# Laying out the adjacency stream in 8192-byte, 256-byte aligned rows, independent of the blocks it is used in

## The chip, the cores and the metric

The kernel runs on the 8 NeuronCores of one Trainium2 chip. The cores share no data: each has its own 1250 of the 10000 output rows. The metric is the device time of the slowest core, in microseconds (us).

## What is computed

```python
h = item_feat @ W_item.T + b_item            # 10000 x 128
b = user_feat @ W_user.T + b_user            # user_feat is x
x = layernorm(x + relu(adj @ h + b))         # adj is 10000 x 10000, fp32
```

Nearly all of the work is `adj @ h`. A core reads its 1250 rows of adj once (50 MB in fp32), and all of item_feat (5 MB).

## The kernel before

On each core adj is held transposed: the 10000 items lie on the partitions in 79 blocks (78 of 128 items and a rest of 16), and a block has 1250 columns, one for each output row. Blocks form groups of four (`GROUPS`: the rest, a group of two, then 19 groups of four). For blocks of the body (groups 0 to 16) a unit is one block with all 1250 columns. For the tail (the last four groups, 16 blocks) the 1250 columns are cut into three ranges of 498, 496 and 256 (`RANGES`), all 16 blocks of a range come before the next range, and a unit is two blocks of one range: 996, 992 or 512 words for each partition. So two of the three output ranges can be finished while the rest still runs.

What happens to a unit:

- SyncE (SP, in the rows SPq) loads adj^T into the SBUF buffer `raw`, a ring of 20000 words for each partition, 16 blocks long. A load is a chunk: two blocks (10000 bytes for each partition) in groups 2 to 13, one block (5000 bytes) in groups 14 to 16, and one unit (3984, 3968 or 2048 bytes) in the tail. A chunk waits until VectorE is done with the units that lay in its place, and with the chunk eight before it (`LOADS = 8`).
- ScalarE (ACT) rounds the unit to float32r: `adj_hi<-raw` in `split`, line 412.
- VectorE (DVE) forms the remainder `adj_lo = raw - adj_hi`, line 470, which also frees the place in `raw` (`lo_ready`).
- TensorE (PE) adds three products into the accumulators, `adj_hi*h_lo`, `adj_hi*h_hi` and `adj_lo*h_hi`: nine matmuls for a block of the body, six for a unit of the tail, line 344.

Beside this, `h` is made group by group from `items` (line 323 on TensorE), four groups ahead of its use. When a range is complete, VectorE adds the bias and the residual (`residual`, writes `y`, line 478), TensorE centres the rows (`centre_rows`, writes `ps_y`), ScalarE makes sums of squares and the standard deviation (`spread`, lines 418 and 423), and VectorE scales (`normalise`, lines 486 and 491). For ranges 0 and 1 these steps stand between later units in each engine's program, at a fixed unit: `spread(0)` comes after the fourth unit of range 1, `spread(1)` after the last unit of range 2. Range 2 has its steps at the very end. All orders are written out by hand, and each engine runs its own in order. Each chunk's row for a partition follows the last one in DRAM without a gap. Because the first chunk is 80000 bytes long, all later chunks begin 128 bytes past a multiple of 256, and the rows inside them begin at any multiple of 16 (10000-byte rows) or 8 (5000-byte rows).

## Time and profile before

| what | value |
|---|---|
| runs | 186.36, 186.70, 187.09 us; median 186.7 us |
| profiled execution | span 186.1 us on the slowest core (core 2); all cores 184.3 to 186.1 us |
| busy, share of the span | PE 92%, PE weight loads 77%, VectorE 76%, ScalarE 60% |
| DMA | 56.75 MB, mean 305 GB/s over the span |
| chain that ended last | DMA 59%, PE 21%, VectorE 11%, ScalarE 6% |

The time of the profiled execution is its span, 186.1 us, from the first to the last instruction of the slowest core; the fastest of the three timed runs is 0.3 us above it and the median 0.6 us above it. Matmuls are pipelined, so a high PE share does not say that PE works at its peak; the weight loads (PEld) show its pace better. A load's "time to landing" runs from the issue to the semaphore and includes its wait behind earlier loads.

### The profile page before, as it was taken

Reading aid. Unit: us, or ns where it says so; the run is one execution under the profiler, and the core shown is the slowest. Engines: PE = TensorE matmul, PEld = TensorE weight load, DVE = VectorE, ACT = ScalarE, POOL = GpSimd, SP = SyncE. Lnnn points to the kernel's source line nnn. Section 1 sums busy time; section 2 is a strip of 40 time slices with the busy share of each in tenths; the row PEclk is TensorE's granted clock in tenths of the full one; section 3 lists DMA queues with packets and bytes.
Section 4 is the critical chain, followed back from the end, with each engine's and each line's share of the span. In section 5 each row is a group of like instructions: output and inputs, shape, how many; then the busy total and the mean of one; then the engine's idle time right before and its main releaser. Section 6 shows DMA issues by size and latency. Waiting matters only on the chain.

```text
span 186.1 us, 2431 instructions; the slowest of 8 cores (184.3 to 186.1 us)
## 1 busy us (share of the span) xinstructions
PE 170.5 (92%) x903; PEld 142.9 (77%) x903; DVE 141.9 (76%) x145; ACT 112.5 (60%) x135; POOL 1.1 (1%) x8
## 2 busy tenths in 40 slices
PE   7508999999999999999999989999999999999961
PEld 2408878888888888888878868888888776777951
DVE  0262776897978978898599868898988877979941
ACT  3131696666646754776566567767676757689441
POOL 2000000000000000000000000000000000000000
PEclk9855889999999999999999999999999999999995
DMA  5999999999999999999999999999999999998702
GB/s 96 279 314 335 342 329 317 345 331 340 328 341 315 338 361 325 324 333 341 329 340 334 334 333 336 322 329 335 331 332 321 339 326 327 340 326 254 190 5 83
DMA packets 12163, 56.75 MB, mean 305 GB/s; under 512 B 1286, under 2 KB 2664, under 8 KB 9080
## 3 DMA queue, kind: packets, MB, share of 16 engines
q1 hardware_dynamic: 12152, 56.60, 92.3%
q8 instruction: 7, 0.11, 0.3%
q14 instruction: 4, 0.03, 0.0%
HBM read 55.96 MB, written 0.64 MB: 304 GB/s over the span
## 4 chain that ended last, share of the span: by engine, by line
DMA 59%; PE 21%; DVE 11%; ACT 6%; SPq 1%; issue 1%; ACTq 0%
DMA raw<-adj_t 53%; PE acc L344 15%; DVE adj_lo L470 9%; DMA items<-item_t 6%; PE ps_h L323 5%; ACT adj_hi L412 3%; ACT squares L418 1%; PE acc L356 1%; DVE o L491 1%; SPq L266 1%; ACT std L423 1%; PE ps_y L365 0%; DVE h_sum L454 0%; DVE rstd L486 0%; SPq L279 0%
## 5 line engine op out<-in xcount | busy, mean ns | idle before, releaser
L470 DVE TENSOR_TENSOR adj_lo<-raw,adj_hi 128x1250 fp32r<-128x1250 f32 (+4 forms) x87 | 113.8, 1337 | 17.3 <-ACT adj_hi L412 16.9
L412 ACT CAST adj_hi<-raw 128x1250 fp32r<-128x1250 f32 (+4 forms) x87 | 96.2, 1140 | 46.7 <-DMA raw<-adj_t 46.5
L344 PE MATMUL acc<-adj_hi,h_lo 128*128 128x496 f32 (+3 forms) x237 | 61.7, 363 | 1.3 <-ACT adj_hi L412 1.1
L344 PE MATMUL acc<-adj_lo,h_hi 128*128 128x496 f32 (+3 forms) x237 | 61.3, 362 | 0.1
L344 PE MATMUL acc<-adj_hi,h_hi 128*128 128x496 f32 (+3 forms) x237 | 59.7, 355 | 0.0
L344 PEld LDWEIGHTS acc<-adj_lo,h_hi 128*128 128x128 f32 (+1 forms) x237 | 39.6, 191 | 9.4 <-DVE adj_lo L470 4.0
L344 PEld LDWEIGHTS acc<-adj_hi,h_lo 128*128 128x128 f32 (+1 forms) x237 | 39.9, 192 | 8.0 <-issue 2.7
L344 PEld LDWEIGHTS acc<-adj_hi,h_hi 128*128 128x128 f32 (+1 forms) x237 | 40.2, 191 | 6.0
L323 PE MATMUL ps_h<-item_side,items 128*128 128x128 f32 (+1 forms) x158 | 23.4, 297 | 7.2 <-DMA items<-item_t 7.2
L323 PEld LDWEIGHTS ps_h<-item_side,items 128*128 128x128 f32 (+1 forms) x158 | 21.4, 208 | 9.4 <-DMA items<-item_t 5.5
L454 DVE TENSOR_TENSOR h_sum<-ps_h,item_side 128x512 f32<-128x512 f32 (+2 forms) x21 | 13.8, 655 | 17.3 <-PE ps_h L323 17.3
L401 ACT CAST h_hi<-h_sum 128x512 fp32r<-128x512 f32 (+2 forms) x21 | 12.4, 592 | 20.8 <-DVE h_sum L454 20.8
L462 DVE TENSOR_TENSOR h_lo<-h_sum,h_hi 128x512 fp32r<-128x512 f32 (+2 forms) x21 | 13.8, 655 | 2.9 <-ACT h_hi L401 2.9
L372 PE MATMUL ps_y<-warm 128*128 128x512 bf16 x8 | 3.5, 625 | 1.2 <-DVE warm L494 1.2
L365 PE MATMUL ps_y<-centre,y 128*128 128x128 f32 (+2 forms) x20 | 2.9, 281 | 1.9 <-DVE y L478 1.9
L365 PEld LDWEIGHTS ps_y<-centre,y 128*128 128x128 f32 (+2 forms) x20 | 2.4, 188 | 2.5 <-issue 2.5
L418 ACT ACTIVATE squares<-ps_y 128x128 f32<-128x128 f32 (+2 forms) x10 | 2.6, 274 | 2.3 <-PE ps_y L365 2.3
L372 PEld LDWEIGHTS ps_y<-warm 128*128 128x128 bf16 x8 | 1.0, 142 | 2.8 <-issue 1.6
L486 DVE RECIPROCAL rstd<-std 128x3 f32<-128x3 f32 (+3 forms) x5 | 0.6, 158 | 3.1 <-ACT std L423 3.1
L356 PE MATMUL acc<-user_side,w_user_res 128*128 128x498 f32 (+2 forms) x6 | 2.3, 512 | 0.0
L478 DVE SCALAR_TENSOR_TENSOR y<-acc,user_side 128x498 f32<-128x498 f32 (+2 forms) x3 | 1.9, 647 | 0.3 <-PE acc L344 0.3
L418 ACT ACTIVATION_READ_ACCUMULATOR squares<-ps_y 128x1 f32 (+2 forms) x10 | 2.0, 202 | 0.0
(16 smaller groups left out, 7.8 us busy)
## 6 DMA issues: line engine op xcount, KB each, us to landing
raw<-adj_t SPq DMA_DIRECT2D x24, 1250.0 KB, 24.5
raw<-adj_t SPq DMA_DIRECT2D x14, 625.0 KB, 14.0
items<-item_t SPq DMA_DIRECT2D x8, 512.0 KB, 21.1
raw<-adj_t SPq DMA_DIRECT2D x8, 498.0 KB, 11.7
raw<-adj_t SPq DMA_DIRECT2D x8, 496.0 KB, 9.6
raw<-adj_t SPq DMA_DIRECT2D x8, 256.0 KB, 6.0
user_side<-user_consts SPq DMA_DIRECT2D x1, 689.5 KB, 8.9
items<-item_t SPq DMA_DIRECT2D x2, 256.0 KB, 12.3
```

The costliest lines, as they stand in the source:

```text
L323: last = nc.tensor.matmul(ps_h[g % 2][0:parts, b, :], items[:, i % ITEM_SLOTS, at:at + parts], w_item_t, start=True, stop=True)
L344: last = nc.tensor.matmul(acc[s][:, 0:rows], weights[0:unit.parts, h_slot, unit.b0 + b, :], moving[0:unit.parts, at:at + rows], start=not ...
L356: nc.tensor.matmul(acc[s][:, 0:rows], w_user_res[:, :], x_t[:, first:first + rows], start=False, stop=False)
L365: last = nc.tensor.matmul(ps_y[s][0:n, q // P, :], y[:, at:at + n], centre[:, :], start=True, stop=True)
L372: nc.tensor.matmul(ps_y[0][:, :, :], warm[:, 0:P], warm[:, :], start=True, stop=True)
L401: nc.scalar.copy(h_hi[0:parts, g % H_SLOTS, 0:blocks, :], h_sum[0:parts, g % H_SUM_SLOTS, 0:blocks, :]).then_inc(h_hi_ready, 1)
L412: nc.scalar.copy(split_of(adj_hi, u), raw_of(unit)).then_inc(hi_ready, 1)
L418: last = nc.scalar.activation(squares[0:n, q // P, :], ps_y[s][0:n, q // P, :], ACT.Square, accum_out=sum_sq[0:n, s, q // P:q // P + 1])
L454: nc.vector.tensor_tensor(h_sum[0:parts, g % H_SUM_SLOTS, 0:blocks, :], ps_h[g % 2][0:parts, 0:blocks, :], bias, ALU.add).then_inc(h_sum_r ...
L462: nc.vector.tensor_tensor(h_lo[0:parts, g % H_SLOTS, 0:blocks, :], h_sum[0:parts, g % H_SUM_SLOTS, 0:blocks, :], h_hi[0:parts, g % H_SLOTS ...
L470: nc.vector.tensor_tensor(split_of(adj_lo, u), raw_of(UNITS[u]), split_of(adj_hi, u).bitcast(FP32), ALU.subtract).then_inc(lo_ready, 1)
L478: nc.vector.scalar_tensor_tensor(out=y[:, first:first + rows], in0=acc[s][:, 0:rows], scalar=b_user_col, in1=x_t[:, first:first + rows], o ...
```

## The change

The loads of adj^T no longer follow the blocks. Units get fixed places in `raw`, which is filled in laps of 16 blocks (20000 words); within a lap the loads are cut every 2048 words for each partition (8192 bytes), wherever a unit ends. The host lays every chunk out so that each partition's row begins at a multiple of 64 words (256 bytes), with padding that is not loaded. A unit that a border crosses needs two loads; ScalarE waits for a load at the first unit that touches it. In the tail, ranges 0 and 1 are cut into three loads of 2048 words and one of 1824 or 1792, range 2 into 1024, 1024, 1024, 512 and 512. A load waits for the last unit that lay in its place, and 16 loads may be in flight.

```diff
-CHUNK_BLOCKS = 2
-ONE_BEFORE = 2
-ONE_FROM = 14
+LINE = 64
+LAP_BLOCKS = 16
+LAP = LAP_BLOCKS * ROWS
+PIECE = 2048
 BODY_UNIT = 1
 TAIL_UNIT = 2
-Chunk = namedtuple("Chunk", "group b0 blocks first_row rows parts words at")
-Unit = namedtuple("Unit", "chunk group b0 blocks first_row rows parts words")
-def lay_out():
...
-    return chunks, units
+Chunk = namedtuple("Chunk", "lap at words parts pitch dram")
+Unit = namedtuple("Unit", "lap at group b0 blocks first_row rows parts words")
+def lay_out_units():
+    units, lap, at = [], 0, 0
+    def place(g, b0, blocks, first, rows):
+        nonlocal lap, at
+        words = blocks * rows
+        if at + words > LAP:
+            lap, at = lap + 1, 0
+        units.append(Unit(lap, at, g, b0, blocks, first, rows, GROUPS[g][2], words))
+        at += words
+    units.append(Unit(0, LAP - ROWS, 0, 0, 1, 0, ROWS, REST, ROWS))
+    for g in range(1, BODY):
+        for b in range(0, GROUPS[g][1], BODY_UNIT):
+            if lap == 0 and at + ROWS > LAP - ROWS:
+                lap, at = 1, 0
+            place(g, b, BODY_UNIT, 0, ROWS)
+    lap, at = lap + 1, 0
+    for first, rows in RANGES:
+        for g in range(BODY, len(GROUPS)):
+            for b in range(0, GROUPS[g][1], TAIL_UNIT):
+                place(g, b, TAIL_UNIT, first, rows)
+    return units
+UNITS = lay_out_units()
+LAPS = UNITS[-1].lap + 1
+TAIL_LAP = LAPS - 1
+def cut(at, end, sizes):
+    cuts = []
+    while at < end:
+        size = min(sizes[min(len(cuts), len(sizes) - 1)], end - at)
+        if end - at - size < PIECE // 4:
+            size = min(end - at, PIECE + PIECE // 4) if len(cuts) >= len(sizes) - 1 else size
+        cuts.append((at, size))
+        at += size
+    return cuts
+def lay_out_chunks():
+    chunks, dram = [], 0
+    def add(lap, at, words, parts):
+        nonlocal dram
+        pitch = -(-words // LINE) * LINE
+        chunks.append(Chunk(lap, at, words, parts, pitch, dram))
+        dram += parts * pitch
+    add(0, UNITS[0].at, ROWS, REST)
+    for lap in range(LAPS):
+        end = max(u.at + u.words for u in UNITS[1:] if u.lap == lap)
+        if lap == 0:
+            cuts = cut(0, end, [1280, 1280, PIECE])
+        elif lap < TAIL_LAP:
+            cuts = cut(0, end, [PIECE])
+        else:
+            cuts, at = [], 0
+            for s, (_, rows) in enumerate(RANGES):
+                n = rows * TAIL_GROUPS * GROUP_BLOCKS
+                last = s == len(RANGES) - 1
+                cuts += cut(at, at + n, [1024, 1024, 1024, 512, 512] if last else [PIECE])
+                at += n
+        for at, words in cuts:
+            add(lap, at, words, P)
+    return chunks, dram
+CHUNKS, ADJ_WORDS = lay_out_chunks()
+def shares(a, b):
+    return a.at < b.at + b.words and b.at < a.at + a.words
+CHUNKS_OF_UNIT = [[c for c, chunk in enumerate(CHUNKS) if chunk.lap == u.lap and shares(chunk, u)] for u in UNITS]
+FIRST_UNIT_OF_CHUNK = [min(u for u in range(len(UNITS)) if c in CHUNKS_OF_UNIT[u]) for c in range(len(CHUNKS))]
+RAW_BEFORE = [max([u for u, unit in enumerate(UNITS) if unit.lap < chunk.lap and shares(chunk, unit)], default=-1)
+              for chunk in CHUNKS]
+GROUP_OF_CHUNK = [UNITS[u].group for u in FIRST_UNIT_OF_CHUNK]
...
-RAW_WORDS = 20000
 SPLIT_WORDS = 7500
-RAW_AT, RAW_BEFORE = ring([c.words for c in CHUNKS], RAW_WORDS)
 SPLIT_AT, SPLIT_BEFORE = ring([u.words for u in UNITS], SPLIT_WORDS)
-LOADS = 8
+LOADS = 16
...
-        raw = sb("raw", [P, RAW_WORDS])
+        raw = sb("raw", [P, LAP])
...
-            at = RAW_AT[unit.chunk] + (unit.b0 - CHUNKS[unit.chunk].b0) * unit.rows
-            return raw[0:unit.parts, at:at + unit.words]
+            return raw[0:unit.parts, unit.at:unit.at + unit.words]
...
-                before = max(RAW_BEFORE[c], c - LOADS)
+                before = max(RAW_BEFORE[c], FIRST_UNIT_OF_CHUNK[c - LOADS] if c >= LOADS else -1)
                 if before >= 0:
-                    sp.wait_ge(lo_ready, LAST_UNIT_OF_CHUNK[before] + 1)
-                src = adj_t[chunk.at:chunk.at + chunk.parts * chunk.words]
-                sp.dma_start(raw[0:chunk.parts, RAW_AT[c]:RAW_AT[c] + chunk.words],
-                             src.rearrange("(p w) -> p w", p=chunk.parts)).then_inc(raw_loaded[c % LOADS], 16)
+                    sp.wait_ge(lo_ready, before + 1)
+                src = adj_t[chunk.dram:chunk.dram + chunk.parts * chunk.pitch].rearrange("(p w) -> p w", p=chunk.parts)
+                sp.dma_start(raw[0:chunk.parts, chunk.at:chunk.at + chunk.words], src[:, 0:chunk.words]
+                             ).then_inc(raw_loaded[c % LOADS], 16)
...
-                while loaded < len(ITEM_PIECES) and ITEM_PIECES[loaded][0] <= CHUNKS[c].group + H_AHEAD and c > ITEMS_AFTER:
+                while loaded < len(ITEM_PIECES) and ITEM_PIECES[loaded][0] <= GROUP_OF_CHUNK[c] + H_AHEAD and c > ITEMS_AFTER:
...
-                unit = UNITS[u]
-                act.wait_ge(raw_loaded[unit.chunk % LOADS], 16 * (unit.chunk // LOADS + 1))
+                for c in CHUNKS_OF_UNIT[u]:
+                    if FIRST_UNIT_OF_CHUNK[c] == u:
+                        act.wait_ge(raw_loaded[c % LOADS], 16 * (c // LOADS + 1))
                 if SPLIT_BEFORE[u] >= 0:
                     act.wait_ge(unit_used, SPLIT_BEFORE[u] + 1)
-                nc.scalar.copy(split_of(adj_hi, u), raw_of(unit)).then_inc(hi_ready, 1)
+                nc.scalar.copy(split_of(adj_hi, u), raw_of(UNITS[u])).then_inc(hi_ready, 1)
```


Both programs use 87 units of the same sizes in the same order; there are 63 loads of adj before and 53 after. The input's host layout (`lay_out_adj`) follows the same tables.

The first place is SyncE's own program from the last item loads to the last load of adj, the kernel before first (`items<-item_t` is a piece of item_feat, `x8` means eight alike):

```order
L254 DMA items<-item_t 128x1024 [waits h_product]
L266 DMA raw<-adj_t 128x1250 [waits lo_ready] x8
L254 DMA items<-item_t 128x512 [waits h_product]
L266 DMA raw<-adj_t 128x1250 [waits lo_ready] x4
L266 DMA raw<-adj_t 128x996 [waits lo_ready] x8
L266 DMA raw<-adj_t 128x992 [waits lo_ready] x8
L266 DMA raw<-adj_t 128x512 [waits lo_ready] x8
L286 DMA out<-o 128x3x128 [waits o_ready]
```


and the changed kernel from the last loads of lap 3 on:

```order
L323 DMA items<-item_t 128x512 [waits h_product]
L335 DMA raw<-adj_t 128x2048 [waits lo_ready]
L335 DMA raw<-adj_t 128x2366 [waits lo_ready]
L335 DMA raw<-adj_t 128x2048 [waits lo_ready] x3
L335 DMA raw<-adj_t 128x1824 [waits lo_ready]
L335 DMA raw<-adj_t 128x2048 [waits lo_ready] x3
L335 DMA raw<-adj_t 128x1792 [waits lo_ready]
L335 DMA raw<-adj_t 128x1024 [waits lo_ready] x3
L335 DMA raw<-adj_t 128x512 [waits lo_ready] x2
L355 DMA out<-o 128x3x128 [waits o_ready]
L359 DMA out<-o 114x128
```


The tail has 13 loads instead of 24, its borders inside ranges 0 and 1 fall into units, and each still waits for VectorE (`lo_ready`), now for a unit of the lap before and never for a unit of the tail.

The second place is ScalarE's program in range 1, with `spread(0)` in its middle, the kernel before:

```order
L412 CAST adj_hi<-raw 128x992 [waits unit_used,raw_loaded7]
L412 CAST adj_hi<-raw 128x992 [waits unit_used,raw_loaded0]
L412 CAST adj_hi<-raw 128x992 [waits unit_used,raw_loaded1]
L412 CAST adj_hi<-raw 128x992 [waits unit_used,raw_loaded2]
L418 ACTIVATE squares,sum_sq<-ps_y 128x128 [waits y_centred]
L418 ACTIVATE squares,sum_sq<-ps_y 128x128 x2
L418 ACTIVATE squares,sum_sq<-ps_y 114x128
L423 ACTIVATE std<-sum_sq,eps_col 128x3 [waits sum_sq_ready]
L423 ACTIVATE std<-sum_sq,eps_col 114x1
L412 CAST adj_hi<-raw 128x992 [waits unit_used,raw_loaded3]
```


and the changed kernel:

```order
L481 CAST adj_hi<-raw 128x992 [waits unit_used,raw_loaded12]
L481 CAST adj_hi<-raw 128x992 [waits unit_used]
L481 CAST adj_hi<-raw 128x992 [waits unit_used,raw_loaded13]
L481 CAST adj_hi<-raw 128x992 [waits unit_used]
L487 ACTIVATE squares,sum_sq<-ps_y 128x128 [waits y_centred]
L487 ACTIVATE squares,sum_sq<-ps_y 128x128 x2
L487 ACTIVATE squares,sum_sq<-ps_y 114x128
L492 ACTIVATE std<-sum_sq,eps_col 128x3 [waits sum_sq_ready]
L492 ACTIVATE std<-sum_sq,eps_col 114x1
L481 CAST adj_hi<-raw 128x992 [waits unit_used,raw_loaded14]
L481 CAST adj_hi<-raw 128x992 [waits unit_used]
```


The casts and their places are the same. Before, each has a load of its own to wait for; now the first of two waits for a load of 2048 words, and the second goes ahead with no wait for a load.

## Rows read from the trace of the kernel before

**Rows 1.** Page, part 2: DMA busy tenths and GB/s by slice.

```profile
DMA  5999999999999999999999999999999999998702
GB/s 96 279 314 335 342 329 317 345 331 340 328 341 315 338 361 325 324 333 341 329 340 334 334 333 336 322 329 335 331 332 321 339 326 327 340 326 254 190 5 83
```

**Rows 2.** Page, part 3: the load queue and HBM traffic.

```profile
q1 hardware_dynamic: 12152, 56.60, 92.3%
...
HBM read 55.96 MB, written 0.64 MB: 304 GB/s over the span
```

**Rows 3.** Page, part 4: the chain that ended last, by line.

```profile
DMA raw<-adj_t 53%; PE acc L344 15%; DVE adj_lo L470 9%; DMA items<-item_t 6%; PE ps_h L323 5%; ACT adj_hi L412 3%; ACT squares L418 1%; PE acc L356 1%; DVE o L491 1%; SPq L266 1%; ACT std L423 1%; PE ps_y L365 0%; DVE h_sum L454 0%; DVE rstd L486 0%; SPq L279 0%
```

**Rows 4.** Waits of the whole span: us in total, times, longest.

```profile
ACT adj_hi L412 <- DMA raw<-adj_t: 46.5, 44, 2.8
...
PEld acc L344 <- DVE adj_lo L470: 4.0, 13, 0.4
```

**Rows 5.** Page, part 6: issues, count, KB each, median us to landing.

```profile
raw<-adj_t SPq DMA_DIRECT2D x24, 1250.0 KB, 24.5
raw<-adj_t SPq DMA_DIRECT2D x14, 625.0 KB, 14.0
items<-item_t SPq DMA_DIRECT2D x8, 512.0 KB, 21.1
...
raw<-adj_t SPq DMA_DIRECT2D x8, 496.0 KB, 9.6
raw<-adj_t SPq DMA_DIRECT2D x8, 256.0 KB, 6.0
```

**Rows 6.** Core 2: window, us, busy by PE, PEld, DVE, ACT, POOL, clock, DMA share, GB/s.

```profile
60.00:124.00 64.00, 63.06 (x348) 54.28 (x347) 53.50 (x48) 40.73 (x39) 0.00 (x0) 1.00 0.99 334
124.00:138.00 14.00, 14.00 (x83) 12.43 (x82) 12.44 (x11) 9.72 (x9) 0.00 (x0) 1.00 0.99 332
138.00:151.00 13.00, 12.96 (x67) 10.45 (x66) 11.56 (x11) 8.64 (x9) 0.00 (x0) 1.00 0.98 330
151.00:164.00 13.00, 12.84 (x57) 9.48 (x57) 10.41 (x10) 8.53 (x9) 0.00 (x0) 1.00 0.99 331
...
172.00:178.00 6.00, 6.00 (x49) 5.86 (x48) 4.46 (x8) 2.29 (x5) 0.00 (x0) 1.00 0.59 155
```

**Rows 7.** Timeline of ScalarE and TensorE, 161 to 168 us.

```profile
161.67 1.02 ACT L412 CAST adj_hi<-raw 128x992 fp32r<-128x992 f32 x1 [0.74 <-DMA raw<-adj_t]
...
163.48 1.03 ACT L412 CAST adj_hi<-raw 128x992 fp32r<-128x992 f32 x1 [0.80 <-DMA raw<-adj_t]
...
164.41 0.27 ACT L418 ACTIVATE squares<-ps_y 128x128 f32<-128x128 f32 x1
...
165.96 6.81 ACT L412 CAST adj_hi<-raw 128x992 fp32r<-128x992 f32 x9
...
167.11 0.69 PE L344 MATMUL acc<-adj_hi,h_lo 128*128 128x496 f32 x2 [0.24 <-ACT adj_hi L412]
```

**Rows 8.** Timeline of the end, 177 to 181 us.

```profile
177.72 0.62 ACT L412 CAST adj_hi<-raw 128x512 fp32r<-128x512 f32 x1 [2.77 <-DMA raw<-adj_t]
...
179.20 0.43 PE L344 MATMUL acc<-adj_lo,h_hi 128*128 128x256 f32 x2
...
180.86 0.48 DVE L478 SCALAR_TENSOR_TENSOR y<-acc,user_side 128x256 f32<-128x256 f32 x1
```

**Rows 9.** The chain that ended last, in order: start us, us, what.

```profile
28.63 0.89 PE ps_h L323 x8
29.52 6.86 PE acc L344 x36
...
45.01 6.87 PE acc L344 x36
...
171.54 6.16 DMA raw<-adj_t
...
180.94 0.40 DVE y L478
```

31 lines of the change are left out of this document (10 added, 21 removed).

## The prediction, made before the changed kernel was run

> **What bounds the kernel now.** I read the slices first. The DMA engines are busy in 9 tenths or more of every slice from the second to the 36th, and the rate barely moves: from the fourth slice on it stays between 315 and 361 GB/s, mostly near 333 [rows 1]. The load queue carries 56.60 MB [rows 2]. Next the chain that ended last: loads of adj^T make up 53% of it, TensorE's accumulation 15% [rows 3]. The waits agree: ScalarE's cast waits 46.5 us for loads, in 44 pieces, while TensorE's weight loads wait only 4.0 us for VectorE [rows 4]. And the loads do not wait for a place to go: a load of two blocks lands 24.5 us after its issue [rows 5], and at 334 GB/s eight of them (10.24 MB) take 30.7 us, so the queue is deep. The stages say how the rate depends on the row length: 334 GB/s with 10000-byte rows, 332 with 5000, 330 and 331 with 3984 and 3968 [rows 6]. So the kernel is bound by its stream of loads, at a rate that more loads in flight can't raise, because the engines are already at a DMA share of 0.98 to 0.99.
>
> The end is bound otherwise. From 163.48 us, where ScalarE last waits for a load that TensorE needs at once, the order is: cast of unit 4 of range 1 (counting as the first, second and so on of its range, this is the fifth) at 165.96 behind `spread(0)`, TensorE from 167.11 [rows 7], then TensorE without a gap until its last accumulation ends at 179.63 [rows 8]. The last load is issued at 171.54 and lands at 177.70 [rows 9]; its cast is followed by `spread(1)` and `normalise(1)`, so that `y` of range 2 starts only at 180.86, 1.2 us after TensorE is ready [rows 8]. In that stretch the DMA share is 0.59 [rows 6]: each load of 256 KB waits for the unit eight before it.
>
> **The change, part by part.**
>
> *Row length and alignment.* Both readings of the stage rows can be costed. From 334 GB/s at 10000 bytes to 330.5 at about 3980 (a ratio of 1.0106), a fixed loss of w bytes for each row gives w x (1/3980 - 1.0106/10000) = 0.0106, so w = 71 bytes [rows 6]. That is 0.7% of a 10000-byte row, 1.4% of a 5000-byte row and 1.8% of a 3980-byte row. If w comes from rows that begin off a 256-byte line, the change removes it all: 121 us x 0.7% + 14 x 1.4% + 25.5 x 1.8% = 0.85 + 0.20 + 0.46 = 1.5 us by 163.5 us. If w is a cost of each row, aligned or not, an 8192-byte row loses 0.87%: the body loses 0.2 us, the two later stages gain 0.07 + 0.24, in sum 0.1 us of gain. No stage of this trace shows a long stretch of aligned rows, so these are the two ends, 0.1 and 1.5 us. I take 1.5, since a row's start is the plainest thing that costs the same in a long and in a short row and that a load of one piece for each partition has.
>
> The rows above fix w at 71 bytes. The Trainium skill, DMA: Bandwidth & Descriptors, section "How a descriptor splits into AXI transactions", says that a transaction must start on a 256-byte line and that what is fetched ahead of an unaligned start is thrown away. Here starts lie at any multiple of 16, on average 120 bytes past a line, so by the page the loss would be 1.2%, 2.4% and 3.0% and the gain 2.6 us; the trace shows a smaller slope than that.
>
> *Borders that ignore the blocks.* In the body a chunk of 2048 words replaces one of 2500, while ScalarE's backlog absorbs such steps; at nothing, and at most the difference in words, 452 x 512 bytes at 334 GB/s, 0.7 us, if the backlog is gone. In range 1 the price is on the path. There each unit of 992 words has had its own load; now units 2 and 3 share one that ends 128 words past unit 3. Their casts waited until 161.67 and 163.48 [rows 7]. At an unchanged rate both start no earlier than 163.5 + 0.2 = 163.7. Two casts of 1.03 us end at 165.7. `spread(0)` takes the 1.45 us from the end of the cast before it (164.51) to 165.96. So unit 4 is cast at 167.2 instead of 165.96: 1.2 us late (its own load is there by 166.9: 2048 words more, 3.1 us). From this unit on TensorE has no gap in the kernel before, so its end moves by the same 1.2 us, from 179.63 to 180.8.
>
> *Sixteen loads in flight and no wait for a unit of the tail.* After the load that landed at 163.48, 8064 words are left, 4.13 MB, or 12.4 us at 334 GB/s: the last lands at 175.8 instead of 177.7. `spread(1)` and `normalise(1)` then end 1.9 us earlier, ahead of TensorE, and `y` of range 2 no longer waits for them but for TensorE: at 180.8 instead of 180.86. The 1.2 us lost above are the 1.2 us won here. What follows `y` (5.2 us to the end of the span) stays.
>
> *The start.* The two first chunks of 1280 words instead of 1250 add 31 KB ahead of the items that TensorE waits for, 0.1 us, and TensorE's early delay is made up while the stream is the bound. Two waits for loads in one unit, where a border crosses it, cost only the later load.
>
> The sum: -1.5 (rate) +1.2 (paired units) -1.2 (the end) +0.1 = -1.4 us on a span of 186.1, that is 184.7. The span is 0.6 us below the median of the runs, so 185.3 us in their terms; I say 185.2.
>
> **The rivals.**
>
> *B: the rate rises by far more.* The cap near 334 may be what unaligned traffic allows, not what the memory allows: single slices reach 345 and 361 GB/s [rows 1]. At 345 the loads up to 163.5 us save 160 x (1 - 334/345) = 5.1 us: a span of 181.0. Beyond it TensorE binds. Group 4 ends at 51.88; twelve groups of 0.89 + 6.86 us, sixteen blocks of the tail at a quarter of 6.86 each, two times eight centring matmuls (as long as the eight of `ps_h`, 0.89 us each time, an estimate) and the 5.2 us of the end make 51.9 + 93.0 + 27.4 + 1.8 + 5.2 = 179.3 [rows 9]. So B gives 179.9 to 181.7 in terms of the runs. Against it: three row lengths, all the same within 1.2%. The Trainium skill, HBM Reference, section "Specifications (TRN2)", gives an effective 358 GB/s for a core; by that the time would be TensorE's 179.9.
>
> *C: the rate stays.* The loss belongs to the row, or w is noise between windows. Then -0.1 +0.1 leaves a span of 186.1, or 186.7. For it: the spread between slices is larger than the effect I build on.
>
> *D, slower: the rate falls because all rows now begin at multiples of 8192 bytes.* The DMA engines read different partitions' rows at the same time. With 10000-byte rows their addresses differ in the low bits, with 8192 they agree, and if they meet in the same part of the memory they queue there. The nearest slow row is 315 GB/s, the lowest full slice [rows 1]: 6% less would be 9.6 us more. A fall of 1% to 3% gives +1.6 to +4.8 us, 188.3 to 191.5. It decides from a fall of 0.6% (1 us over 160). Against it: the item loads have 4096-byte rows, and slices in which they take part are no slower [rows 1, 5]. [...]
>
> **How the numbers follow.** A (forecast, 184.2 to 186.2) 0.43; B 0.17; C (186.2 to 187.3) 0.25; D 0.15. Below 0.5% (0.9 us) this kernel's runs can't be told from no change. Faster: nearly all of A up to 185.8, 0.36, and B, together 0.53. Same: the rest of A and most of C, 0.29. Slower: D and a little of C, 0.18. The range reaches into B and D: 180.8 to 188.6; A's own range is narrower.
>
> **What would show it.** In the new trace: GB/s in 60 to 124 us of 336 to 337 in place of 334 (B: 345 or more; C: 334; D: under 332). Casts in range 1 in pairs, the second without a wait; TensorE's last accumulation near 179.3; the last load landed near 174.5, with a DMA share of 0.9 until then; `y` of range 2 right behind TensorE, not behind `normalise(1)`. I am wrong if aligned rows change the rate in either direction by more than 1%, or if the slowest engine's share of a deep queue lands late although the bytes flow.

## The result, and the profile after

| kernel | median of runs, us | range, us |
|---|---|---|
| before | 186.71 (14 runs) | 185.90 to 187.38 |
| changed | 186.03 (14 runs) | 185.41 to 186.67 |

The ratio is 0.9963, with a 95% interval of 0.9945 to 0.998: the change gives 0.7 us, 0.4%. The forecast was 185.2 us, 1.5 us less than before; the gain was less than half of that. Ratios, here and below, leave out the few executions in the slower state (one die at a lower clock, or over 1.5% above the fastest of the same kernel); the medians beside them are over all runs.

One number of the base has to be corrected first. In every run shown here, of every kernel, the time is 1.73 to 1.86 us above the span of the longest core. The profiled execution of the changed kernel has a span of 184.2 us and a time of 185.99. The one of the kernel before, span 186.1, was by that an execution of some 187.9 us, 1.2 us above its own median; its own time is not on record, so this is an estimate. Reading the two spans side by side (186.1 and 184.2) would show a gain of 1.9 us that is mostly not there. A second execution of the old program, with eight unused semaphores (below, `e1_idle_semaphores`), took 186.99 us with a longest span of 185.2; where I compare traces I use both.

The page of the changed kernel: the DMA slices, the traffic, the chain by line, and the costliest load group (count, KB, median us to landing).

```profile
DMA  5999999999999999999999999999999999999110
GB/s 128 274 303 350 352 327 340 365 322 347 343 347 338 337 344 335 346 304 331 322 336 337 352 328 345 348 337 342 349 331 348 339 336 342 342 322 298 49 55 28
...
HBM read 55.96 MB, written 0.64 MB: 307 GB/s over the span
...
PE acc L413 47%; DMA raw<-adj_t 29%; PE ps_h L392 7%; DMA items<-item_t 7%; DVE adj_lo L539 2%; ACT adj_hi L481 1%; PE ps_y L434 1%; PE acc L425 1%; SPq L335 1%; DVE h_sum L523 0%; ACT squares L487 0%; DVE y L547 0%; SPq L348 0%; DVE o L560 0%; SPq L323 0%
...
raw<-adj_t SPq DMA_DIRECT2D x39, 1024.0 KB, 23.5
```

The loads are the same 56 MB. They fall from 53% of the chain to 29%, and TensorE's accumulation rises from 15% to 47% [rows 3]. The last three slices are nearly empty, where before only the last two were [rows 1]. The stages of core 2, columns as in [rows 6]:

```profile
60.00:124.00 64.00, 63.25 (x350) 54.22 (x349) 53.27 (x47) 40.10 (x39) 0.00 (x0) 1.00 1.00 336
124.00:138.00 14.00, 12.96 (x73) 10.85 (x72) 11.25 (x10) 10.03 (x10) 0.00 (x0) 1.00 1.00 341
138.00:151.00 13.00, 13.00 (x72) 11.38 (x71) 11.78 (x12) 8.82 (x10) 0.00 (x0) 1.00 1.00 343
151.00:164.00 13.00, 13.00 (x64) 10.94 (x63) 11.02 (x11) 8.87 (x13) 0.00 (x0) 1.00 0.99 337
...
172.00:178.00 6.00, 6.00 (x53) 5.96 (x52) 5.30 (x12) 3.97 (x15) 0.00 (x0) 1.00 0.03 10
```

Against 334, 332, 330 and 331 GB/s [rows 6] this core's stream is faster in every stage. One core and one execution are not enough to read a rate, though. The mean of the eight cores, in GB/s:

| us | before | before, `e1` | `e4` (old order, rows on lines) | changed |
|---|---|---|---|---|
| 20 to 60 | 332 | 334 | 339 | 342 |
| 60 to 124 | 335 | 336 | 335 | 337 |
| 124 to 151 | 330 | 333 | 334 | 342 |
| 151 to 164 | 334 | 331 | 326 | 331 |

So the stream gained 3% in two stages, almost nothing in the longest one and nothing in the last. From 172 us on core 2's loads have nothing left to do (share 0.03, where 0.59 stood). And in 124 to 138 its TensorE is busy for only 12.96 of 14 us, where it was busy throughout. The waits (us, times, longest) and the chain of core 2 in order of time say where:

```profile
ACT adj_hi L481 <- DMA raw<-adj_t: 46.1, 36, 2.3
...
PEld acc L413 <- DVE adj_lo L539: 3.0, 10, 0.3
...
PE acc L413 <- ACT adj_hi L481: 1.7, 2, 1.0
```

```profile
98.57 28.49 DMA raw<-adj_t
127.08 1.24 ACT adj_hi L481
128.33 0.14 issue
128.46 1.39 PE acc L413 x6
...
142.79 19.14 PE acc L413 x90
161.93 0.89 PE ps_y L434 x8
162.81 10.87 PE acc L413 x54
173.68 0.89 PE ps_y L434 x8
174.56 4.28 PE acc L413 x36
178.86 0.50 DVE y L547
```

The last load on the chain lands at 127.06 us. After it there is only TensorE, without a gap, for 50.4 us. That holds on every core: on seven of them the last load of the chain lands between 124.1 and 127.1, and on core 0 no load of adj is on the chain at all. Before, it landed at 176.4 to 177.7 us on four cores (2, 3, 4 and 6), at 145 to 164 on three, and at 103 on one. In `e1` it landed between 175.8 and 176.8 us on six cores. So the change did move the bound: from the stream to TensorE's queue, for the last 50 us. And the unit that starts this queue came late. ScalarE's casts at that place, first before, then changed (core 2):

```profile
118.97 2.38 ACT L412 CAST adj_hi<-raw 128x1250 fp32r<-128x1250 f32 x2 [1.24 <-DMA raw<-adj_t]
122.61 1.24 ACT L412 CAST adj_hi<-raw 128x1250 fp32r<-128x1250 f32 x1 [0.74 <-DMA raw<-adj_t]
124.67 1.24 ACT L412 CAST adj_hi<-raw 128x1250 fp32r<-128x1250 f32 x1 [0.82 <-DMA raw<-adj_t]
```

```profile
119.29 2.38 ACT L481 CAST adj_hi<-raw 128x1250 fp32r<-128x1250 f32 x2 [1.95 <-DMA raw<-adj_t]
123.82 1.24 ACT L481 CAST adj_hi<-raw 128x1250 fp32r<-128x1250 f32 x1 [1.63 <-DMA raw<-adj_t]
127.08 2.37 ACT L481 CAST adj_hi<-raw 128x1250 fp32r<-128x1250 f32 x2 [2.03 <-DMA raw<-adj_t]
```

The unit cast at 124.67 and 127.08 is number 52 (the rest is 0, the tail begins with 63). It lies at words 5000 to 6250 of its lap. The borders are at 6144 and 8192, so it waits for 1942 words that it does not use, 0.99 MB or 2.9 us at 341 GB/s. Before, groups from the 14th on were loaded block by block, with no such words. The same unit over all cores, with others around it (median start of the cast over the 8 cores, from each core's timeline, and the last three lines of TensorE and VectorE), us:

| place | before | before, `e1` | changed | `e4` |
|---|---|---|---|---|
| unit 43 | 107.39 | 107.23 | 105.72 | 106.37 |
| unit 49 | 118.86 | 118.67 | 117.33 | 117.16 |
| unit 52 | 124.60 | 124.31 | 125.57 | 122.86 |
| unit 62, last of the body | 144.78 | 144.44 | 143.61 | 143.66 |
| unit 74, fourth of range 1 | 163.42 | 162.54 | 161.42 | 162.19 |
| unit 86, the last | 176.47 | 175.81 | 172.51 | 174.82 |
| TensorE: last `ps_h` of the body | 139.68 | 139.93 | 140.23 | 139.14 |
| TensorE: first centring | 161.81 | 161.20 | 160.59 | 160.50 |
| `y` of range 2 | 179.87 | 179.31 | 177.80 | 178.42 |

Up to unit 49 the stream is 1.3 to 1.5 us ahead of before. At unit 52 it is 1.0 to 1.3 us behind, and TensorE reaches its last `ps_h` 0.3 to 0.5 us later than before. From there it takes 37.6 us to `y` of range 2, without a gap, where it took 39.4 to 40.2 us: in the old order TensorE's weight loads waited for `adj_lo` in this stretch, 1.2 to 3.2 us on every core, and in some cores `y` waited for `normalise(1)` as well. The last cast is 3.3 to 4.0 us earlier than before, of which TensorE can use only as much as it used to wait.

The columns come from executions of different rounds. Two measures within one execution don't depend on that. The first is the step from the cast of unit 49 to that of unit 52 (median over the cores): 5.7, 5.8 and 5.7 us in before, `e1` and `e4`, and 7.8, 7.9 and 7.8 us in the changed kernel, `e2` and `e5`, which have the same borders. The second is how long TensorE takes for group 14 (units 51 to 54), from one `ps_h` to the next. On core 2, before and then changed:

```profile
124.20 1.05 PE L323 MATMUL ps_h<-item_side,items 128*128 128x128 f32 x8
131.95 1.05 PE L323 MATMUL ps_h<-item_side,items 128*128 128x128 f32 x8
```

```profile
124.45 1.05 PE L392 MATMUL ps_h<-item_side,items 128*128 128x128 f32 x8
133.99 1.05 PE L392 MATMUL ps_h<-item_side,items 128*128 128x128 f32 x8
```

That is 7.75 us with nothing to wait for, and 9.53 us. The eight cores of the changed kernel take 7.83, 10.30, 9.53, 8.55, 8.92, 9.48, 8.95 and 8.48 us (cores 0 to 7, median 8.9); the medians of before, `e1` and `e4` are 7.8, 7.75 and 7.75. So the waits for units 51 and 52, each of which a border crosses now, cost TensorE 0.1 to 2.5 us, 1.8 us on the slowest core.

The end of core 2, TensorE and VectorE:

```profile
178.43 0.39 PE L413 MATMUL acc<-adj_lo,h_hi 128*128 128x256 f32 x2
178.86 0.48 DVE L547 SCALAR_TENSOR_TENSOR y<-acc,user_side 128x256 f32<-128x256 f32 x1 [1.30 <-PE acc L413]
```

As forecast, `y` now waits for TensorE and no longer for `normalise(1)`; it does so on all eight cores, where before it did on cores 0, 1, 5 and 7 only, and in `e1` on cores 4 and 6 only.

### The profile page after: what moved, and what is told of

Same layout as the page of the kernel before. It is cut to its first block, busy times and chain, and to the rows that moved or that the text cites. A ratio compares the mean times of both kernels' runs of the same rounds, so it can differ in the third digit from the quotient of the medians.

```text
span 184.2 us, 2388 instructions; the slowest of 8 cores (181.9 to 184.2 us)
## 1 busy us (share of the span) xinstructions
PE 169.0 (92%) x903; PEld 142.9 (78%) x903; DVE 141.2 (77%) x145; ACT 111.6 (61%) x135; POOL 1.1 (1%) x8
## 4 chain that ended last, share of the span: by engine, by line
PE 56%; DMA 36%; DVE 3%; ACT 2%; SPq 1%; issue 1%
PE acc L413 47%; DMA raw<-adj_t 29%; PE ps_h L392 7%; DMA items<-item_t 7%; DVE adj_lo L539 2%; ACT adj_hi L481 1%; PE ps_y L434 1%; PE acc L425 1%; SPq L335 1%; DVE h_sum L523 0%; ACT squares L487 0%; DVE y L547 0%; SPq L348 0%; DVE o L560 0%; SPq L323 0%
## 5 line engine op out<-in xcount | busy, mean ns | idle before, releaser
L413 PE MATMUL acc<-adj_lo,h_hi 128*128 128x496 f32 (+3 forms) x237 | 60.3, 357 | 0.1
L392 PE MATMUL ps_h<-item_side,items 128*128 128x128 f32 (+1 forms) x158 | 24.2, 305 | 7.5 <-DMA items<-item_t 7.5
L392 PEld LDWEIGHTS ps_h<-item_side,items 128*128 128x128 f32 (+1 forms) x158 | 22.1, 215 | 9.8 <-DMA items<-item_t 6.5
```

The lines of the kernel that those rows point to most:

```text
L392: last = nc.tensor.matmul(ps_h[g % 2][0:parts, b, :], items[:, i % ITEM_SLOTS, at:at + parts], w_item_t, start=True, stop=True)
L413: last = nc.tensor.matmul(acc[s][:, 0:rows], weights[0:unit.parts, h_slot, unit.b0 + b, :], moving[0:unit.parts, at:at + rows], start=not ...
```

## The experiments

Ratios are to the kernel before, run on the same chip in the same rounds, with 95% intervals. That kernel itself took 186.7 to 190.7 us in different rounds, so ratios of different rounds compare only roughly; where it matters I say so. `e1` to `e4` share rounds, as do `e5` to `e8`, then `e9`, `e11`, `e12` and `e13`, then the four `f`, then the two `g`.

### Alignment and row length

**Every row off the line**, each row 16 bytes further than the last (`e3_rows_off_line`).

```diff
-        pitch = -(-words // LINE) * LINE
+        pitch = words + 4
```

> The changed kernel with one difference: each partition's row in DRAM begins 16 bytes further on than a pitch of 8192 would put it, so rows begin at any multiple of 16 bytes, as in the kernel before. Theory A (the start of a row off a 256-byte line costs the rate): 60 to 124 us fall from 337 GB/s back to about 334, and the time rises by 0.5 to 1.5 us to 186.6 to 187.5. Theory L (the gain comes from row length, deeper queue or the order of the end, not from alignment): rate and time as in the changed kernel, 186.0 within 0.3.

Measured: 197.76 us, ratio 1.0536 [1.0478, 1.0594], by the ratio 10.0 us slower. Both theories missed: A had 0.5 to 1.5 us. The slices of its slowest core, core 3:

```profile
DMA  5999899999999999999889999999999999732011
GB/s 107 283 302 310 312 337 336 326 324 339 334 334 341 358 347 345 310 346 320 296 310 332 339 345 352 338 320 350 333 358 325 334 326 343 286 141 95 9 39 40
```

In 60 to 124 us this core moves 334 GB/s, as before did [rows 6], though single slices fall to 296. Yet the loads end in a tail of 286, 141 and 95 GB/s, and the DMA share in 60 to 124 us is only 0.95 while loads are queued for 25 us. I read this as DMA engines that no longer finish together, so that each load is ready only when its last engine is; no view here shows the engines one by one, so it stays a reading. It is the effect I had named as what would make me wrong, in the experiment and not in the change.

**All rows half a line off**, pitch unchanged (`e13_rows_128_off`).

```diff
-    chunks, dram = [], 0
+    chunks, dram = [], LINE // 2
```

> The changed kernel with all of adj^T shifted by 128 bytes in DRAM: a pitch of 8192 as changed, but every row begins in the middle of a 256-byte line. With a pitch of 8208 (rows at any multiple of 16) the changed kernel took 5.4% longer, with 8448 it stayed. Theory A (each row off a line wastes what lies ahead of its start, 128 of 8192 bytes): the rate falls by about 1.5%, to 334 to 337, and the time rises to 186.5 to 188.0. Theory S (at 8208 it was not the waste but its uneven spread over the DMA engines, since the engines' rows have different offsets): no more than that here, a DMA share of 0.98 or more, and all cores within 2 us of each other. If off-line rows as such cost 5%: 195 or more.

Measured: 191.11 us, 1.0166 [1.0132, 1.0199], so 2.0% above the changed kernel's ratio (of other rounds), with a share of 0.97 and 331 GB/s in 60 to 124 us (core 2), against 1.00 and 336. So the start of a row matters by itself, in this order of loads, and more than theory A had (0.5 to 2.0 us; 2.0% are 3.8 us). And the offset isn't all: these starts lie 128 bytes past a line, those of `e3` 120 on average, and `e3` loses nearly three times as much.

**The old order with its rows on lines** (`e4_before_rows_on_line`): pitches of 10240 and 5120 bytes in the body and of 4096 and 2048 in the tail; chunks, waits and their order as before.

```diff
-            at += parts * n * rows
+            at += parts * pitch_of(n * rows)
```

> The kernel before with each partition's row padded so that all rows begin on 256-byte lines (10000-byte rows at a pitch of 10240, 5000 at 5120); chunks, waits and 8 loads in flight as before. Theory A: 1.0 to 2 us faster than before (184.7 to 185.7), with 336 to 341 GB/s where before shows 332 to 334. Theory L: 186.7 us, rates unchanged. If alignment of the start and the 8192-byte pitch both matter, it lies between.

Measured: 186.33 us, 0.9965 [0.9941, 0.999]. Alignment alone, in the old order, gives as much as the whole change. Against `e1`, of the same rounds, the table of units shows how: 1.5 us ahead by unit 49, 0.35 us at unit 74. The long rows gain more than I had forecast (0.85 us), the short ones nothing (I had 0.66 us). The table of rates adds that the gain comes early, 339 against 334 GB/s in 20 to 60 us, and that in 60 to 124 us, still with long rows, there is none (335 against 336).

**Rows of 10000 bytes in the new order**, off lines and on them (`f3_rows_10000_off`, `f4_rows_10240`).

```diff
-LINE = 64
+LINE = 4
-PIECE = 2048
+PIECE = 2500
```

> The changed kernel with its stream cut every 2500 words, rows of 10000 bytes following each other without a gap and so beginning at any multiple of 16, as in the kernel before; order of loads, laps, 16 in flight as changed. The same offsets with rows of 8192 (pitch 8208) took 5.4% longer than before. Theory A (off-line rows cost by their waste alone): 186.7 to 187.5 where before is 186.7, ratio 1.000 to 1.004. Theory S (it is the step near 8192 that makes offsets costly, by uneven DMA engines): ratio near 1.00 here and DMA share 0.98. If 16 loads in flight let uneven engines drift apart: ratio above 1.02.

`f4` has `PIECE = 2560` and `LINE = 64`.

> The changed kernel cut every 2560 words: rows of 10240 bytes on 256-byte lines. Rows of 4096 bytes were 0.6% slower against before than rows of 8192. If a row costs something by itself (theory W: 70 bytes), rows of 10240 gain 0.2%, at most: 0.994 to 0.996 of before. If 8192 is favoured by the memory: 0.998 or more.

Measured: `f3` 189.44 us, 1.0081 [1.0055, 1.0106]; `f4` 187.90 us, 0.9998 [0.9968, 1.0027]. Alignment, with slightly longer pieces, gives 0.8%, 1.5 us. `f3` says something else as well: it has the row starts of the kernel before, rows as long or longer, and 334 GB/s in 124 to 151 us (mean of the cores) where before has 330 and 333 in its two traces, and is still 0.8% slower than before. So the new order of loads, with pieces of 2500 words and no alignment, costs about 1.5 us. Unit 52 is cast at 126.2 and 125.8 us (median), after a wait of 2.8 and 2.9 us for its load, and group 14 takes TensorE 9.2 and 9.1 us. `f4` is 0.35% above the changed kernel's ratio though unit 52 waits for fewer words behind it (1430 in place of 1942). In the tail its pieces are longer, and there TensorE waits again, near 152 us, for 0.4 to 0.9 us on six cores.

**A pitch that is no multiple of 8192** (`e5_pitch_8448`).

```diff
-        pitch = -(-words // LINE) * LINE
+        pitch = -(-words // LINE) * LINE + LINE
```

> The changed kernel with a pitch of 8448 bytes between the partitions' rows instead of 8192: rows still begin on 256-byte lines, but no longer at multiples of 8192. With rows 16 bytes off (a pitch of 8208) the changed kernel had become 5% slower. Theory A (only the start on a 256-byte line matters): as the changed kernel, 186.0 us within 0.4. Theory G (the changed kernel is fast because its rows follow each other without a gap, or because of the 8192-byte steps): slower, between 188 and 197.8. Theory D of the prediction (equal low address bits cost the rate): faster, 343 GB/s or more.

Measured: 186.36 us, 0.9956 [0.9925, 0.9986], the changed kernel's ratio. Rival D falls: with pitches that are multiples of 8192 bytes the kernel is no slower than with 8448.

**Rows of 4096 bytes** (`e9_rows_4096`).

```diff
-PIECE = 2048
+PIECE = 1024
-LOADS = 16
+LOADS = 28
```

> The changed kernel with its stream cut every 1024 words (rows of 4096 bytes, still on 256-byte lines) and 28 loads in flight. Theory A (alignment is what counts, a row costs nothing by itself): rates as in the changed kernel, 186.0 within 0.5 us. Theory W (a loss of some 70 bytes for each row, aligned or not, my second reading): twice as many rows lose 0.9% more, 334 to 336 GB/s where the changed kernel has 339 to 342, and 1 to 1.5 us more.

Measured: 188.64 us, 1.0023 [1.0005, 1.0042], 0.6% or 1.1 us above the changed kernel's ratio. That is the size of theory W and not of theory A, although unit 52 now waits for 918 words behind it in place of 1942. Much of it lies in one stretch: 306 GB/s in 138 to 151 us (mean of the cores), where the changed kernel has 339. Whether an aligned row costs something by itself, or this stretch has another cause, is open.

### Semaphores, loads in flight, items

> The kernel before with 8 more semaphores that nothing uses, 40 in all instead of 32 of its own. In the changed kernel each run lies 1.8 us above its longest span, while the profiled span of the kernel before was only 0.6 us below the median. Theory S (the 8 semaphores cost time outside the span, in the program's entry or exit): about 0.5 to 1.2 us slower than before, with the spans unchanged near 186. Theory N (semaphores cost nothing, the profiled span of before was merely a long one): 186.7 us, ratio 1.000 within 0.2%, and the time lies 1.8 us above the spans.

> The changed kernel with 8 loads in flight instead of 16, and so 8 semaphores fewer; layout and alignment as changed. Theory S: the time outside the span falls by 0.5 to 1.2 us; since 8 loads of 1 MB still keep the DMA engines busy, the span stays near 184.2 in the body, and the time is 185.0 to 185.6 us. Theory N: the time outside the span stays, and the fewer loads in flight make the last loads wait for units of the tail again: 186.0 to 186.8 us, no faster than the changed kernel.

> The changed kernel with the second and third item pieces (768 KB) issued before the first full chunk of adj and the user constants, so that TensorE's products for groups 3 and 4 need not wait until 15.6 us. Theory P (TensorE is now the bound on some cores from its start and on the others from 128 us on): the cores that are bound by TensorE from the start gain up to 4 us, the others nothing, and the slowest core 0 to 0.7 us: 185.2 to 186.0. Theory L (the loads still bind everywhere): 186.0, unchanged.

The edits: eight unused semaphores in the kernel before; `LOADS = 8` in the changed kernel; `ITEMS_AFTER = 0` in it. Measured: 187.14 us, 1.001 [0.9984, 1.0036]; 186.57 us, 0.9976 [0.9945, 1.0007]; 186.84 us, 0.9977 [0.9946, 1.0009]. The semaphores cost nothing that can be seen: `e1` too lies 1.73 to 1.81 us above its spans. With eight loads in flight unit 74 is cast at 162.5 in place of 161.4 us, but the runs don't tell the two kernels apart. Nor do they show a gain from an earlier start of the items, within 0.3%.

### A lighter TensorE

To see what the stream alone would give, the third product was cut to 32 columns (`e6` from before, `e7` from changed); then VectorE's remainder too (`e11`, `e12`); then that product was also kept to one matmul a unit (`f1`, `f2`). These kernels leave most of the third product out.

```diff
+                            cols = 32 if part == 2 else rows
-                            last = nc.tensor.matmul(acc[s][:, 0:rows], weights[0:unit.parts, h_slot, unit.b0 + b, :],
-                                                    moving[0:unit.parts, at:at + rows],
+                            last = nc.tensor.matmul(acc[s][:, 0:cols], weights[0:unit.parts, h_slot, unit.b0 + b, :],
+                                                    moving[0:unit.parts, at:at + cols],
```

> The kernel before with most of the third product left out: each matmul of adj_lo*h_hi has 32 columns instead of 498, 496 or 256, so that TensorE can't be what limits; output is not the reference's. All loads, casts and waits stay. Theory P (before is bound by its loads from about 70 us on): nearly unchanged, 183 to 186 us. If TensorE mattered more than I think: under 183.

> The changed kernel with the same part of the third product left out (32 columns for each matmul of adj_lo*h_hi); output is not the reference's. Theory P (the stream got 1.5 to 2.5% faster, but TensorE, without a gap from 128 us on or from the start, keeps most of it): 179 to 182 us, that is 2 to 3% below the light kernel before, while the full kernels differ by 0.4%. Theory L (the stream's gain is itself small, 0.4%): the same 0.3 to 0.5% below the light kernel before.

> The kernel before with VectorE's adj_lo and TensorE's third product cut to 32 columns for each unit and matmul; the output is not the reference's. All loads and casts stay. Both engines are then light, and the time is that of the stream and what follows the last load. The last load of before landed at 177.7 us in the profile, the end follows 8.4 us later, of which VectorE's share falls away: I expect 184 to 187 us.

> The changed kernel with the same cut on both engines; the output is not the reference's. Theory E (the stream itself ends 4 to 6 us earlier, but TensorE and VectorE, which are as busy as the stream, take what follows 128 us and 169 us at their own pace): 178 to 182 us, 2 to 3% below the light kernel before, though the full kernels differ by 0.4%. Theory L (the stream gains only 0.4%): 0.3 to 0.6% below the light kernel before.

> The kernel before with the third product all but left out (one matmul of 32 columns for each unit instead of three or two full ones, by which TensorE's group falls below 5.8 us) and VectorE's adj_lo cut to 32 columns; the output is not the reference's. The first light pair still had TensorE without a gap at the end, since its small matmuls wait for their weight loads. Both theories: bound by the stream up to its last load, so 1 to 2 us below the full kernel before, as the first light one was.

> The changed kernel with the same work left out. Theory E (the stream reaches each byte of range 1 some 2 us earlier than before, 1.3%, and finishes 3 us earlier at the end; TensorE keeps that): 1.3 to 2.5% below the lighter kernel before. Theory L (it isn't TensorE that keeps it): 0.3 to 0.6% below.

| order | third product | and VectorE | and one matmul a unit |
|---|---|---|---|
| before | `e6` 0.9998 [0.998, 1.0017] | `e11` 0.9937 [0.9916, 0.9957] | `f1` 0.9901 [0.9863, 0.9939] |
| changed | `e7` 0.9939 [0.9918, 0.9961] | `e12` 0.9903 [0.987, 0.9937] | `f2` 0.984 [0.9806, 0.9874] |

From before to changed the pairs differ by 0.6, 0.3 and 0.6%. Those are about the sizes of theory L (0.3 to 0.6%); theories P and E, by which TensorE keeps a gain of 1.3 to 3%, missed in all three. Another engine takes part in each: in `e7` VectorE had no gap from 170 to 178 us, in `e12` TensorE had none from 168.6 to 179.8 us, and in `f2` ScalarE casts ten units in a row from 168.92 to 175.51 us before it comes to `spread(1)`. The last pair, 186.02 and 184.86 us with four runs each, is 1.2 us apart where the full kernels are 0.7 us apart. That may be TensorE's part, but the difference is within the intervals: that TensorE's work hides some of the stream's gain is shown by the chains of the full kernel, and not by these runs. The last load in the chain of the slowest core (start, us), `f1` and then `f2`:

```profile
172.75 3.86 DMA raw<-adj_t
```

```profile
147.01 26.29 DMA raw<-adj_t
```

It lands at 176.6 us in `f1`, at 173.3 in `f2`; what follows takes 8.4 and 9.9 us, so half of these 3.3 us is lost behind the last load.

### The borders

**One load for each unit of the tail** (`g1_tail_by_unit`), all else as in the changed kernel; and **lap 3 by unit too** (`g2_lap3_by_unit`, with `LOADS = 28`), which puts an end to unit 52's extra words but makes 5000-byte rows.

```diff
-                last = s == len(RANGES) - 1
-                cuts += cut(at, at + n, [1024, 1024, 1024, 512, 512] if last else [PIECE])
+                cuts += cut(at, at + n, [TAIL_UNIT * rows])
-LOADS = 16
+LOADS = 24
```

> The changed kernel (rows of 2048 words on 256-byte lines in the body) with a load for each unit in the tail (996, 992 or 512 words, padded in DRAM to 256-byte lines) and 24 loads in flight. Theory O (the new order of loads itself costs time, since units must wait for a load that ends in a later unit, and this ate what alignment gave): 0.5 to 1.5 us faster than the changed kernel, 0.988 to 0.994 of before. Theory T (TensorE, without a gap from 128 us on, decides the end, so the tail's borders cost nothing): as the changed kernel, 0.996 of before within 0.002.

> As g1_tail_by_unit, with the last lap of the body (units 48 to 62) also loaded one unit at a time (1250 words) and 28 loads in flight, so that nothing after 115 us waits for a border behind its own unit. Theory O: another 0 to 0.7 us faster than g1. Theory T: the last wait of TensorE for the stream is near 128 us, and it ends one unit's border earlier at most, 0.3 us. If shorter rows (5000 bytes) cost the rate what they save in borders: as g1.

```diff
-            cuts = cut(0, end, [PIECE])
+            cuts = cut(0, end, [PIECE] if lap < TAIL_LAP - 1 else [ROWS])
```

Measured: `g1` 188.56 us, 0.989 [0.9865, 0.9914]; `g2` 189.33 us, 0.9943 [0.9907, 0.9979]. `g1` has the best ratio of all complete kernels, 2.1 us under the kernel before, 190.67 us in these rounds. It was meant to show whether the borders inside the tail's units cost something, 0.5 to 1.5 us by theory O, and the number fits that theory. The trace does not: no load of adj is on the chain of any core of `g1` after 131.5 us, as in the changed kernel after 127.1, and TensorE goes from the last `ps_h` to `y` of range 2 in 37.5 us (142.92 to 180.42, medians), against 37.6. Nothing that happened to the tail's loads could reach its end in either kernel. The changed kernel was not run in those rounds, on another chip, in which the old order was at its slowest. How much of the 0.989 comes from the rounds is open, and with it whether theory O has some truth.

Within the rounds `g1` and `g2` compare well. Their casts around unit 52 on core 2:

```profile
118.37 1.24 ACT L480 CAST adj_hi<-raw 128x1250 fp32r<-128x1250 f32 x1 [0.70 <-DMA raw<-adj_t]
121.22 2.38 ACT L480 CAST adj_hi<-raw 128x1250 fp32r<-128x1250 f32 x2 [1.61 <-DMA raw<-adj_t]
125.74 1.24 ACT L480 CAST adj_hi<-raw 128x1250 fp32r<-128x1250 f32 x1 [1.62 <-DMA raw<-adj_t]
128.47 2.37 ACT L480 CAST adj_hi<-raw 128x1250 fp32r<-128x1250 f32 x2 [1.50 <-DMA raw<-adj_t]
```

```profile
122.94 1.24 ACT L480 CAST adj_hi<-raw 128x1250 fp32r<-128x1250 f32 x1 [1.37 <-DMA raw<-adj_t]
125.55 1.24 ACT L480 CAST adj_hi<-raw 128x1250 fp32r<-128x1250 f32 x1 [1.37 <-DMA raw<-adj_t]
```

Over the cores unit 52 is cast at 128.25 us in `g1` and 125.52 in `g2`, 2.7 us earlier, of which 1.0 us stood already at unit 46, ahead of the lap that differs. So cutting that lap by unit is worth 1.7 us at unit 52. TensorE shows the same: group 14 takes 9.7 us in `g1` and 8.1 in `g2` (medians), and the last `ps_h` comes at 142.92 and 141.31. Then `g2` loses it: from 116 to 148 us its stream runs at 325 GB/s with 5000-byte rows, that of `g1` at 334 (means over the cores), and at the first centring, at 163.06 us, the two are level. In time `g2` is no faster than `g1`, so no run turned the border's cost into time won. One window of core 4, `g1` and then `g2`:

```profile
124.00:132.00 8.00, 6.81 (x37) 5.33 (x35) 5.50 (x7) 3.81 (x4) 0.00 (x0) 1.00 1.00 335
```

```profile
124.00:132.00 8.00, 8.00 (x47) 7.11 (x46) 6.90 (x6) 5.29 (x5) 0.00 (x0) 1.00 0.99 303
```

## Why the prediction was wrong, by its steps

*The bound before: right.* Four cores were bound by loads until 176 to 178 us, and six in `e1`. The base was wrong: I took the profiled span to lie 0.6 us below the median, but the span leaves out 1.8 us of every run, and that execution was a long one.

*Rate: right in direction, too small, and of another shape.* I forecast 1.5 us by 163.5 and 336 to 337 GB/s in 60 to 124; core 2 shows 336. In the new order the stream gained more than that. The load with which unit 74 could be cast had landed by 160.45 us (unit 73 waited for it, median), against 162.5 to 163.4 for unit 74 before: 2.1 to 3.0 us, though it carries 128 words more. The kernels apart give 0.8 us of time in the old order (`e4` against `e1`) and 1.5 us in the new one with 10240-byte rows (`f4` against `f3`). So the start of a row does matter. My fit of 71 bytes for each row was not borne out: short rows gained nothing in `e4`, and 10000-byte rows, for which it gives 0.7% everywhere, gained 2.6 to 2.9% in 20 to 60 us and 0.2 to 0.5% in 60 to 124 us. The match of 336 GB/s was therefore partly luck.

The Trainium skill, DMA: Bandwidth & Descriptors, section "How a descriptor splits into AXI transactions", has unaligned starts fetch bytes that are thrown away, for which I had worked out 2.6 us. (Rows of 3968 bytes begin 0 or 128 bytes past a line and not at any multiple of 16, which takes 0.1 us off that sum.) The 2.1 to 3.0 us of the stream agree with it, and so does `e13`, with 2.0% of the time for 128 of 8192 bytes, or 1.6%. The uneven stages and the 0.35 us of `e4` at unit 74 don't, and that `e3` costs 5.8% against the changed kernel, with 334 GB/s in 60 to 124 us, is more than such bytes explain.

*Borders in the body: this step failed.* I costed it "at nothing, and at most the difference in words, 452 x 512 bytes at 334 GB/s, 0.7 us". I compared the size of a chunk with that of the two-block chunk, and overlooked that the kernel before loads groups 14 to 16 block by block, and that a border across a unit makes it wait for up to a whole piece. At unit 52 that is 1942 words, 2.9 us. It took the stream's lead of 1.3 to 1.5 us and left a lag of 1.0 to 1.3 us, at the last place at which TensorE waits for anything. For TensorE it is 1.2 us in group 14 at the median core, 1.8 us on core 2 and 0.7 us on core 7, the next slowest. Taken out, with all else as it is, core 7 would be the slowest with a span of 183.2 us, 1.0 us below 184.2; that is an estimate, and it is about what the result lacks against the forecast. `g2` against `g1` confirms 1.7 us at unit 52 and 1.6 us in group 14, and `f3` shows that the order alone costs time; that the border accounts for all that is missing is argued from the traces, and no timed run isolates it.

*Paired units in range 1: as described, but of no effect.* The casts do come in pairs, the second without a wait:

```profile
161.65 1.95 ACT L481 CAST adj_hi<-raw 128x992 fp32r<-128x992 f32 x2 [1.36 <-DMA raw<-adj_t]
...
165.05 1.93 ACT L481 CAST adj_hi<-raw 128x992 fp32r<-128x992 f32 x2
```

The unit after `spread(0)` is cast at 165.05, while TensorE comes to it at 166.9 (162.81 and three units of 1.36 us). So the +1.2 us of this term did not occur.

*The end: as described, but worth less.* `y` of range 2 stands behind TensorE, the loads end early, and the share from 172 us on is 0.03 (I had 0.9 until 174.5, since I underrated the stream). But I had TensorE's end move with the stream up to 163.5 us, and this overlap was wrong. After unit 52 TensorE can win back only what it waited before. From the last `ps_h` to its last accumulation it took 39.9 us in before and 39.2 in `e1` (medians), and takes 37.4 now; the quickest core takes 37.1. So the terms that I dated after 125 us, -0.66 of the rate and +1.2 of the pairs, don't add up one by one: the faster and less held-up stream ends these waits, and whatever it gains beyond that is lost.

The last term, -1.2 for `y` that no longer waits for `normalise(1)`, I had read from core 2 of one execution. There it did come: `y` stood 1.23 us behind TensorE's last accumulation and stands 0.04 us behind it now. But on the median core of that execution it was 0.04 us, in `e1` 0.4, and on the slowest core of `e1` 0.1. So this term was too large, and what it met was a quirk of the profiled execution.

For the medians of the cores, `e1` to changed, the table gives -0.8 us up to TensorE's `ps_h` near 124 (124.41 to 123.62), +1.1 from there to the last `ps_h` (the border), and -1.8 to `y` of range 2, of which TensorE's own waits are about 1.2 and the end of `normalise(1)` 0.6: together -1.5. The runs say -0.7. That is not because the slowest core gains less: over the runs on record it lies 1.15 us above the median core in the changed kernel and 1.12 in the kernel before (rounds of `e1`). It is because the kernel before took 187.2 us (median) in the rounds of `e1`, and 186.7 in the rounds of the changed kernel. That is 0.5 us of the 1.5; the rest is within what two single executions differ by.

*The rivals.* C is nearest by the number (186.7 forecast, no change), but not by its reason: the rate did rise. B named the right bound, but not by its rate; its floor of 179.9 us assumed that TensorE is never kept waiting. Core 0 shows what else is in that floor. Its matmuls have no gap over 0.15 us after 15.3 us, and still the core has a span of 182.8 us, since TensorE's clock was low at the start (15 to 32 us; the granted share, 0.61, stands ahead of the DMA share and the rate). It had stood idle from 7.8 to 15.3 us, waiting for items, and in 12 to 28 us it was granted 0.50, the lower of its two levels, 1.2 GHz:

```profile
15.00:32.00 17.00, 16.74 (x60) 13.81 (x61) 8.37 (x10) 8.67 (x9) 0.00 (x0) 0.61 1.01 348
```

On that core the group's 36 matmuls first take 6.86 us at 32.80; on core 2 they do so at 29.80, 3 us earlier. D is refuted by the result and by `e5`.

What stays open: no run had long aligned rows together with a border-free unit 52. By the table (last `ps_h` at 139.14 in `e4`, and 37.6 us of TensorE after it) such a kernel would have `y` of range 2 some 1.1 us earlier than the changed one; that is an estimate, and it assumes that the stream keeps TensorE fed afterwards. Open too is why the aligned 5000-byte rows of `e4` gained nothing, why 60 to 124 us gained next to nothing in either order, why 8192-byte rows suffer so much more from starts that differ than from one common offset, and why there are single slow stretches, as the slice of 304 GB/s near 80 us in the changed stream.

## What to carry over

Before a stream is cut without regard to the units that use it, count for each unit the words past its own end that its last load brings, and price them at the stream's rate. That costs nothing while the consumer has a backlog, and everything at the last unit for which it waits; find that unit in the chain, since no gain after it reaches the end. And compare spans only after adding what the runs have beyond them, and with more than one execution and core: here one profile was some 1.2 us off its own median, more than the effect, and a term of 1.2 us was read from a wait that only one of its cores had in full.

## What was not expected of the hardware

- With 8192-byte rows, starting every row 128 bytes off a line costs 2.0% (`e13` 1.0166 against 0.9963), and starting each at another multiple of 16 bytes 5.8% (`e3`, 1.0536); with 10000-byte rows the same kind of offset costs 0.8% (`f3` against `f4`). In `e3` the loss shows as a DMA share of 0.95 with a full queue, at 334 GB/s (60 to 124 us); in `e13` as a share of 0.97 and a lower rate, 331 GB/s against 337 (means of the cores); in `f3` neither moves much, 0.99 and 335 GB/s.
- Alignment raised the rate in some stages and not in others: 342 GB/s in place of 332 and 334 in 20 to 60 us, but 337 in place of 335 and 336 in 60 to 124 us, though before and changed each have one row length in both stages.
- Device time was 1.73 to 1.86 us above the longest core's span in all runs.
- The kernel before took 186.7, 187.0, 187.2, 188.1, 188.2 and 190.7 us (medians) in different rounds, a spread of 2%, five times the effect of the change.
